# Start-up order of a convolution, attention and expert kernel, and the order of its second and third convolutions

**Trace summary.** One profiled execution on the slowest core, in us unless ns is written; L12 is line 12 of the kernel. 1 busy time (PEld: TensorE's weight loads), 2 busy tenths in 40 slices (PEclk: granted clock), 3 DMA queues, 4 the chain that ended last, 5 costly groups with the idle time before them and its releaser, 6 DMA issues.

```text
span 932.3 us, 15910 instructions
## 1 busy us (share of the span) xinstructions
PE 763.8 (82%) x5062; PEld 520.5 (56%) x5062; DVE 488.3 (52%) x1373; ACT 513.8 (55%) x923; POOL 285.2 (31%) x328
## 2 busy tenths in 40 slices
PE   0699999999999999999809588999683089999990
PEld 0244444444444445444409566887563089999990
DVE  0544355453554554544252477897666156665661
ACT  0477677677676776767520034665351166676760
POOL 3045100110110110030050122465455336666651
PEclk9999999999999999999855558999795589999996
DMA  9688348588686875754000480122221358787835
GB/s 228 174 214 184 72 147 258 185 252 236 185 264 208 254 234 167 235 135 102 15 22 1 154 337 13 38 35 29 26 37 27 112 153 214 205 214 209 205 49 175
DMA packets 81597, 139.97 MB, mean 150 GB/s; under 512 B 34460, under 2 KB 64486, under 8 KB 75410
## 3 DMA queue, kind: packets, MB, share of 16 engines
q1 hardware_dynamic: 58774, 83.00, 30.2%
q0 software_dynamic: 22752, 56.04, 24.5%
HBM read 105.41 MB, written 35.48 MB: 151 GB/s over the span
## 4 chain that ended last, share of the span: by engine, by line
PE 61%; issue 10%; POOL 9%; DMA 7%; DVE 5%; ACT 5%; SPq 2%; another core or an unknown queue 1%; POOLq 0%; DVEq 0%; ACTq 0%
PE ps L491 15%; PE ps L477 10%; PE ps L517 9%; POOL od L1167 4%; PE ps L590 4%; POOL xs L1159 3%; DMA od<-yo,xs 3%; PE ps L623 3%; PE ps L508 3%; PE ps L505 3%; PE ps L506 2%; PE ps L645 2%; PE ps L618 2%; PE ps L535 2%; DMA ws<-in_wreg 1%
## 5 line engine op out<-in xcount | busy, mean ns | idle before, releaser
L1222 DVE TENSOR_TENSOR Bl<-Bt,Bh 112x512 fp32r<-112x512 f32 x98 | 67.8, 692 | 140.6 <-ACT Bt L800 140.6
L491 PE MATMUL ps<-A,wr 60*48 60x512 f32 x1176 | 140.4, 608 | 0.2 <-issue 0.2
L1228 DVE SCALAR_TENSOR_TENSOR Ct<-ps,wr,A 112x512 f32<-112x512 f32 x98 | 70.9, 750 | 76.6 <-PE ps L508 76.6
L477 PE MATMUL ps<-xin,w 108*128 108x512 f32 x196 | 99.3, 629 | 6.4 <-DMA xin<-in_xh 6.4
L806 ACT ACTIVATE Dt<-Ct,wr 112x512 f32<-112x512 f32 x98 | 69.4, 722 | 49.1 <-DVE Ct L1228 49.0
L517 PE MATMUL ps<-Dt,w1p 112*96 112x256 f32 x392 | 94.4, 384 | 1.6 <-ACT Dt L806 1.6
L517 PEld LDWEIGHTS ps<-Dt,w1p 112*96 112x96 f32 x392 | 64.4, 165 | 42.6 <-issue 24.6
L1167 POOL DMA_INDIRECT od<-yo,xs x40 | 64.2, 1605 | 59.5 <-DVE yo L1564 52.8
L792 ACT ACTIVATE A<-ps,v 128x512 f32<-128x512 f32 x98 | 72.2, 790 | 17.6 <-PE ps L477 11.8
L491 PEld LDWEIGHTS ps<-A,wr 60*48 60x48 f32 x1176 | 37.1, 122 | 77.8 <-issue 77.8
L770 PE MATMUL ps<-w2r,hh 128*128 x240 | 73.0, 366 | 0.7 <-issue 0.2
(11 more groups left out here) (235 smaller groups left out, 1700.9 us busy)
## 6 DMA issues: line engine op xcount, KB each, us to landing
w1r<-w1d SPq DMA_DIRECT2D x20, 1155.0 KB
xin<-in_xh SPq DMA_DIRECT2D x49, 432.0 KB
w1d<-w1o POOLq DMA_DIRECT2D x8, 1155.0 KB, 5.7
w2d<-w2o POOLq DMA_DIRECT2D x8, 1152.0 KB, 5.8
w2r<-w2d SPq DMA_DIRECT2D x8, 1152.0 KB, 15.0
wr<-in_wreg SPq DMA_DIRECT2D x98, 72.8 KB
w1f<-in_ew POOLq DMA_DIRECT2D x8, 768.0 KB, 6.6
w1o<-in_ew POOLq DMA_DIRECT2D x8, 768.0 KB, 7.7
```

The costliest lines, as they stand in the source:

```text
L477: mm(ps[0:MR, k % 2, 0:N], w0[:, :], xin[:, gy, half, :], start=True, stop=True).then_inc(s_conv0, 1)
L491: last = mm(ps[c:c + GI, 2 + m, 0:N], wr[g * CG:g * CG + GA, gy, dy * MI + g * GI:dy * MI + (g + 1) * GI], A[g * CG:g * CG + GA, (k + m) % ...
L1222: ve.tensor_tensor(Bl[:, k % 2, :], Bt[:, k % 2, :], Bh[:, k % 2, :].bitcast(F32), ALU.subtract).then_inc(s_Bl, 1)
L1228: ve.scalar_tensor_tensor(Ct[:, k % 2, :].rearrange("p (r b) -> p r b", b=B), ps[0:MO, 4 + k % 2, 0:N].rearrange("p (r b) -> p r b", b=B), ...
```

**Old kernel.**

| item | value |
|---|---|
| time, median of 3 runs | 934.58 us (928.75 to 934.96) |
| profiled execution | 933.96 us, span 932.3 us, mean granted TensorE clock 0.888 |
| PE busy / ACT busy / DVE busy | 763.8 us (82%) / 513.8 us (55%) / 488.3 us (52%) |
| 0 to 40 us: PE busy, DMA share, rate | 10.55 us, 0.95, 224 GB/s |
| 108 to 170 us: PE busy, DMA share, rate | 58.01 of 62 us, 0.59, 180 GB/s |
| 410 to 470 us: PE busy, DMA share, rate | 51.24 of 60 us, 0.36, 77 GB/s |
| 470 us to the end: PE busy, granted clock | 342.73 of 462 us, 0.80 |

**Computes.**

```python
# x: (32, 3, 224, 224); conv(x, w, stride, pad); bn(x, s, b) = x * s + b, by channel; gelu is exact
x = gelu(bn(conv(x, w0, 1, 1), s0, b0))                  # 3 -> 12 channels
y = gelu(bn(depthwise3x3(x), sdw, bdw))                  # own weights in each of 7 x 7 regions
x = gelu(bn(pointwise(y), spw, bpw) + x)                 # own 12 x 12 weights in each region
x = gelu(bn(conv(x, w1, 4, 0), s1, b1))                  # first convolution after the regions, 48 channels
x = gelu(bn(conv(x, w2, 2, 0), s2, b2))                  # second
x = bn(conv(x, w3, 2, 0), s3, b3)                        # third: 192 channels, 7 x 7 tokens
h = concat(cls_tok, tokens)                              # (32, 50, 192)
k = (sin(freq * (sin(freq * (z @ w1.T + b1)) @ w2.T + b2)) @ w3.T + b3) * exp(-t * deltas)
h = h + fft_conv(layernorm(h), k) + layernorm(h) * bias
h = h + moe_block(layernorm(h))                          # 12-head attention, then 8 experts, top 2
```

**Modification.** The first transfers are put in another order. The head of pk (w0) and the tail of qk (what the filter needs) come first, then regions 0 and 1, the rest of pk, regions 2 and 3, the rest of qk and small constants, then regions 4 to 6. The GELU scales (v0) and the padding weights are issued by GpSimd's queue; GpSimd's first expert loads wait for the sixth conv0 product. The filter's exponentials, sines and products are placed around the first conv0 products, before the first depthwise product, and VectorE does them before it splits the first weights. In conv2 the loop over halves becomes the inner one. conv3 and the tokens run one region step later, and the waits for the constants move to where these are used.

```diff
--- before.py
+++ after.py
@@ -242,7 +242,7 @@
         s_w = [sem(f"s_wreg{g}") for g in range(G)]
         s_init = sem("s_init")
         s_v0, s_gap, s_pz = sem("s_v0"), sem("s_gap"), sem("s_pz")
-        s_wz = sem("s_wz")
+        s_wz, s_qf, s_pkr, s_decay = sem("s_wz"), sem("s_qf"), sem("s_pkr"), sem("s_decay")
         s_conv0, s_dw, s_pw, s_conv1, s_conv2, s_conv3 = (sem(n) for n in
             ("s_conv0", "s_dw", "s_pw", "s_conv1", "s_conv2", "s_conv3"))
         s_w0s, s_ws, s_Bl, s_ph = (sem(n) for n in ("s_w0s", "s_ws", "s_Bl", "s_ph"))
@@ -315,23 +315,20 @@
                                  hs[32 * (g % 4):32 * (g % 4) + B, g // 4, :].rearrange("b (o c) -> b o c", o=1)
                                  ).then_inc(s_hd, 16)
 
-            sp.dma_start(pk[:, :], pack).then_inc(s_pk, 16)
+            w0_end, f_start = PK["w1"][0], QK["k3"][0]
+            sp.dma_start(pk[:, 0:w0_end], pack[:, 0:w0_end]).then_inc(s_pk, 16)
+            sp.dma_start(qk[:, f_start:], qpack[:, f_start:]).then_inc(s_qf, 16)
             load_region(0, 0)
-            for g in range(2):
-                o, n = g * CG, PK["v"][0]
-                sp.dma_start(v0[o:o + GI, :], pack[g * GI:(g + 1) * GI, n:n + 4]).then_inc(s_v0, 16)
-                sp.dma_start(v0[o + GI:o + GA, :], pack[MI:MA, n:n + 4].rearrange("(s g c) n -> g s c n", s=2, g=2)[g]).then_inc(s_v0, 16)
-                sp.dma_start(v0[o + GA:o + CG, :], pack[0:CG - GA, n:n + 4]).then_inc(s_v0, 16)
-                sp.dma_start(w1p[o:o + GI, :], pack[g * GI:(g + 1) * GI, PK["w1"][0]:PK["w1"][0] + 4 * 96]).then_inc(s_gap, 16)
-            sp.dma_start(w1p[GI:CG, :], pack[MI:MI + CG - GI, PK["w1"][0]:PK["w1"][0] + 4 * 96]).then_inc(s_gap, 16)
-            sp.dma_start(wr[GA:CG], wreg[0:G, MI:MI + CG - GA].rearrange("g p n -> p g n")).then_inc(s_gap, 16)
-            sp.dma_start(ws[GI:CG], wreg[0:G, MI:MI + CG - GI, 3 * MI:].rearrange("g p n -> p g n")).then_inc(s_gap, 16)
-            sp.dma_start(qk[:, :], qpack).then_inc(s_const, 16)
+            load_region(1, 0)
+            sp.dma_start(pk[:, w0_end:], pack[:, w0_end:]).then_inc(s_pkr, 16)
+            for gy in range(2, 4):
+                load_region(gy, 0)
+            sp.dma_start(qk[:, 0:f_start], qpack[:, 0:f_start]).then_inc(s_const, 16)
             sp.dma_start(row[:, :], rows[0:1, :]).then_inc(s_const, 16)
             sp.dma_start(s3bc[:, :], s3.to_broadcast([128, D])).then_inc(s_const, 16)
             sp.dma_start(b3bc[:, :], b3.to_broadcast([128, D])).then_inc(s_const, 16)
             sp.dma_start(iot[:, :], iota).then_inc(s_const, 16)
-            for gy in range(1, G):
+            for gy in range(4, G):
                 load_region(gy, 0)
 
             sp.wait_ge(s_fdve, 15)
@@ -521,8 +518,8 @@
             def conv2(it):
 
                 pe.wait_ge(s_E, (it + 1) * G)
-                for half in range(2):
-                    for dy in range(2):
+                for dy in range(2):
+                    for half in range(2):
                         last = mm(ps[64 * half:64 * half + C2, 7, 0:G * 64], pkc("w2", 96, dy * C2, dy * C2 + C2),
                                   Et[:, :, half].rearrange("p g b (o d) -> p g (b o) d", d=2)[:, :, :, dy],
                                   start=(dy == 0), stop=(dy == 1))
@@ -537,22 +534,21 @@
                                   pkc("w3", 112, dy * D, dy * D + D), start=(dy == 0), stop=(dy == 1))
                 last.then_inc(s_conv3, 1)
 
+            pe.wait_ge(s_qf, 16)
+            mm(ps[0:16, 7, 0:TOK], qkc("f", 0, 16, 3), qkc("f", 16, 16 + TOK, 3), start=True, stop=True).then_inc(s_fpe, 1)
             pe.wait_ge(s_w0s, 2)
             conv0(0, 0)
-
-            pe.wait_ge(s_const, 16 * 5)
-            mm(ps[0:16, 7, 0:TOK], qkc("f", 0, 16, 3), qkc("f", 16, 16 + TOK, 3), start=True, stop=True).then_inc(s_fpe, 1)
+            pe.wait_ge(s_fact, 2)
+            mm(ps[0:16, 7, 64:64 + TOK], qkc("f", 66, 82, 16), fa[:, 5, :], start=True, stop=True).then_inc(s_fpe, 1)
             conv0(1, 0)
-            pe.wait_ge(s_fact, 1)
-            mm(ps[0:16, 7, 64:64 + TOK], qkc("f", 66, 82, 16), fa[:, 5, :], start=True, stop=True).then_inc(s_fpe, 1)
-            pe.wait_ge(s_gap, 16 * 5)
-            pe.wait_ge(s_pz, 1)
-            depthwise(0, 0)
-            pe.wait_ge(s_fact, 2)
+            pe.wait_ge(s_fact, 3)
             for h in range(2):
                 last = mm(ps[0:DC, 7, 128 + 64 * h:128 + 64 * h + TOK], qkc("w3", h * DC, h * DC + DC, 16), fa[:, 4, :],
                           start=True, stop=True)
             last.then_inc(s_fpe, 1)
+            pe.wait_ge(s_gap, 16 * 5)
+            pe.wait_ge(s_pz, 1)
+            depthwise(0, 0)
 
             def region(r):
 
@@ -562,13 +558,15 @@
                     conv0(k + 3, it)
                 if r >= 1:
                     conv1((r - 1) % G, (r - 1) // G)
-                if r % G == 1 and r > G:
+                if r % G == 2 and r > G:
                     conv3(it - 1)
                 pointwise(k, it)
                 pointwise(k + 1, it)
                 if r + 1 < G * G:
                     depthwise(k + 2, it)
                 if r % G == 0 and r:
+                    if r == G:
+                        pe.wait_ge(s_pkr, 16)
                     conv2(it - 1)
 
             for r in range(G * G):
@@ -576,6 +574,7 @@
             conv1(G - 1, G - 1)
             conv2(G - 1)
             conv3(G - 1)
+            pe.wait_ge(s_const, 16 * 5)
 
 
 
@@ -819,17 +818,17 @@
                               scale=pk[p, PK["v"][0] + 6:PK["v"][0] + 7], bias=pk[p, PK["v"][0] + 7:PK["v"][0] + 8])
                 last.then_inc(s_F, 1)
 
-            act.wait_ge(s_v0, 16 * 6)
-            gelu_conv0(0, 0)
-            gelu_conv0(1, 0)
-
+            act.wait_ge(s_decay, 1)
+            for h in range(2):
+                last = fn(kt[:, 1, h, :], qkc("t"), ACT.Exp, scale=kt[:, 0, 0, h:h + 1])
+            last.then_inc(s_fact, 1)
             act.wait_ge(s_fdve, 6)
             fn(fa[:, 5, :], fa[:, 3, :], ACT.Sin).then_inc(s_fact, 1)
             act.wait_ge(s_fdve, 12)
             fn(fa[:, 4, :], fa[:, 3, :], ACT.Sin).then_inc(s_fact, 1)
-            for h in range(2):
-                last = fn(kt[:, 1, h, :], qkc("t"), ACT.Exp, scale=kt[:, 0, 0, h:h + 1])
-            last.then_inc(s_fact, 1)
+            act.wait_ge(s_v0, 16 * 6)
+            gelu_conv0(0, 0)
+            gelu_conv0(1, 0)
             act.wait_ge(s_gap, 16 * 5)
 
             def region(gy, it, more=True):
@@ -846,7 +845,9 @@
                 gelu_region(k, it)
                 gelu_region(k + 1, it)
 
-            for gy in range(LEAD):
+            region(0, 0)
+            act.wait_ge(s_pkr, 16)
+            for gy in range(1, LEAD):
                 region(gy, 0)
             with act.Fori(0, G - 1) as it:
                 for gy in range(LEAD, G + LEAD):
@@ -986,6 +987,18 @@
             gp = nc.gpsimd
             gp.memset(nhalf[:, :], -0.5).then_inc(s_kt, 1)
             pool.wait_ge(s_kt, 1)
+            n = PK["v"][0]
+            for g in range(2):
+                o = g * CG
+                pool.dma_start(v0[o:o + GI, :], pack[g * GI:(g + 1) * GI, n:n + 4]).then_inc(s_v0, 16)
+                pool.dma_start(v0[o + GI:o + GA, :], pack[MI:MA, n:n + 4].rearrange("(s g c) n -> g s c n", s=2, g=2)[g]).then_inc(s_v0, 16)
+                pool.dma_start(v0[o + GA:o + CG, :], pack[0:CG - GA, n:n + 4]).then_inc(s_v0, 16)
+            pool.dma_start(wr[GA:CG], wreg[0:G, MI:MI + CG - GA].rearrange("g p n -> p g n")).then_inc(s_gap, 16)
+            pool.dma_start(ws[GI:CG], wreg[0:G, MI:MI + CG - GI, 3 * MI:].rearrange("g p n -> p g n")).then_inc(s_gap, 16)
+            n = PK["w1"][0]
+            for g in range(2):
+                pool.dma_start(w1p[g * CG:g * CG + GI, :], pack[g * GI:(g + 1) * GI, n:n + 4 * 96]).then_inc(s_gap, 16)
+            pool.dma_start(w1p[GI:CG, :], pack[MI:MI + CG - GI, n:n + 4 * 96]).then_inc(s_gap, 16)
 
             def load_half(n):
 
@@ -1042,6 +1055,7 @@
             gp.tensor_copy(tk[:, :, 1:], tki[:, 1:].unsqueeze(1).to_broadcast([1, NE, CAP // TS - 1]))
             gp.memset(tk[:, :, 0:1], -1.0)
             gp.tensor_copy(pidf[:, :], pidx[:, :]).then_inc(s_cons, 1)
+            pool.wait_ge(s_conv0, 6)
             for n in range(2):
                 load_half(n)
 
@@ -1265,25 +1279,20 @@
                     last = ve.tensor_tensor(hs[0:n, g, :], hs[0:n, g, :], b3bc[0:n, :], ALU.add)
                 last.then_inc(s_hs, 1)
 
+            dve.wait_ge(s_qf, 16)
+            for h in range(2):
+                last = ve.tensor_scalar(kt[:, 0, 0, h:h + 1], qkc("k3", 2 + h, 3 + h), -1.0, None, ALU.mult)
+            last.then_inc(s_decay, 1)
+            filter_sine(0)
+            ve.memset(A[:, :, 0:RS + 2:RS + 1, :], 0.0)
+            ve.memset(ps[32:CG, 2:4, :], 0.0).then_inc(s_pz, 1)
+            filter_sine(1)
+            ve.memset(Ft[:, :, :], 0.0)
```

(23 more changed lines are left out.)

**Estimate beforehand.** The prediction took the tower to be bound by TensorE, busy nearly all the time from 40 us on and idle for loads before. Its terms, 21 + 12 + 1 = 34 us off 934.6 us, gave 900.5 us, range 892 to 911 us.

**Effect.** Faster: a run takes 4.4% less time than it did.

The changed kernel takes 891.16 us (median of 10 runs, 883.1 to 896.63) against 932.11 us of the kernel before (median of 10, 926.41 to 934.96): 41 us less. The ratio is 0.9558, with a 95% interval of 0.9518 to 0.9598. Four of the ten runs (892.27 to 896.63 us) are slow ones, over 1.5% above the fastest execution of this kernel; the other six have a median of 889.5 us. The forecast was 900.5 us with a range of 892 to 911 us, so the time lies just under the range and the gain of 34 us was put too small. The profiled execution took 878.58 us, span 876.9 us.

The account below looks back on a forecast made before the run.

Parts of the forecast that it names:

- The start: Before the tower's steps: first GELU behind a depthwise product moves from 39.81 to near 18.5 us, 21 us off (16 to 25).
- the filter's sines: In the start, ahead of the first depthwise product: the filter's sines are done near 10.5 us.
- the two GELUs of the first convolution: In the start, behind the sines: GELU table and two GELUs of 0.78 us last until about 13.5 us.
- The wait ahead of the third convolution: TensorE's waits for conv2's GELU: six of seven go, 12 us, the product unchanged at 1.58 us; the last stays.
- The order of the second convolution: conv2 with alternating halves may save 0.2 us seven times, about 1 us.
- The rival, a slower time near 945 us,: Padding weights land near 40 us, expert loads stall regions (13 us), conv3's 12 us kept: about 945 us; slower by over 1%: 0.02.

**Why the prediction was right in its direction and too small in its size.**

The kernel was forecast to go from 934.6 to 900.5 us, 34 us less; it lost 41 us (932.11 to 891.16 us), which is just beyond the range's 892 us. The main cause of the measured outcome is in two nearly equal halves: the tower's steps begin 20.5 us sooner, and its rows of regions from the second on are shorter, by 3.9 us in most cases, of which 2.0 us are a wait of TensorE ahead of the third convolution and 1.6 us a clock that the wait had brought down.

**The start: right.** Forecast was 21 us off the first GELU behind a depthwise product (39.8 us); it moved to 19.3 us, 20.5 us off. The steps behind it follow without a pause, so the whole of it reached the end. The forecast named two causes, the expert loads that compete with the first transfers and the order of VectorE's work (the split of region 1's weights ahead of the filter), and single changes bear them out. With only the expert loads held back in the kernel before, region 1's weights landed at 21.0 us instead of 29.1 us and the GELU came at 32.1 us. So GpSimd's loads and SyncE's loads shared one supply. The Trainium skill says the same in "DMA: Bandwidth & Descriptors", section "Issuing engines are not separate DMA queues": transfers started by different engines end up on the same 16 DMA engines and interleave. By that rule the move of small loads to GpSimd's queue gives them no room of their own; the trace agrees, as their landing at 13.9 us in the changed kernel is also what the kernel before reaches (13.85 us) once the expert loads are held back. With only VectorE's program put back to its old order under the new transfers, the GELU came at 29.3 us: the order of the work is worth 10.0 us there. In the old start, moving the split of region 1's weights alone was worth 3.4 us, for the filter then waited for the small constants, until 25.1 us. Each shows its full worth only when the other is there as well. The filter's constants, which now come first, landed at 4.3 us; what their place among the transfers is worth by itself was not measured. The steps in between came about a microsecond later than forecast: the filter's sines done at 11.8 us (forecast near 10.5), the two GELUs of the first convolution done at 14.6 us (13.5), and level with them, at 14.6 us, VectorE's split of the weights with the padding.

**The wait ahead of the third convolution: right in its place, short in its size.** This is the step that failed. The forecast took six waits of 2.0 us, 12 us, held that the product itself moves unchanged at 1.58 us, and had no term for the clock behind the wait. What this term stands for measured 19.8 us instead of 12 us: 17.7 us in five rows and 2.1 us in the last. The waits are gone, as forecast. But the distance from one second convolution to the next fell from 61.1 to 57.3 us in four rows and from 59.6 to 57.3 us in one, 17.7 us in these five. Per row that is 2.0 us of wait and 0.3 us of the product (1.58 to 1.30 us in the chain of work: 0.12 us shorter, and 0.16 us of it now overlap the product ahead), and in four rows 1.6 us more: behind the 2.0 us of idle time the granted clock was 0.50 for about 3.4 us, 1.2 instead of 2.4 GHz, and every product there took longer. The Trainium skill, "TensorE: Matmul & The Clock Gate", section "What's actually happening", states that a gate lets through half or all of the clock by how busy TensorE has been; the trace agrees, with stretches at 0.50 and 1.00.

That the idle time does this, and not the transfers of 233 to 442 GB/s that ran in the same stretch, is shown twice. Of the four stretches at half the clock behind these waits in the trace before, two had no transfer at all (0 GB/s at 231.9 to 234.9 us and at 354.8 to 357.8 us). And it is shown by the kernel before with four idle-filling products ahead of the third convolution: it does more work, still waits for the same GELU, and its rows all take 59.6 us at a clock of 1.00 with transfers at 262 GB/s. Putting the third convolution back in the changed kernel brought the rows of 61.1 us back, and a time of 908.5 us; moving it alone in the kernel before gave rows of 57.3 us, and 906.5 us against 928.9 us. The clue stood in the trace before: the mean clock was 0.97 in each stretch of 60 us from 170 to 410 us and 1.00 from 108 to 170 us, where the first wait falls, and the third convolution's 2.39 us in the second row stood beside 1.58 us in the first. The forecast took the first row for all.

**The order of the second convolution: an error of 1 us.** Forecast were 0.2 us for each of seven. It takes 1.72 us in the old order and 1.71 us in the new, and putting the old order back in the changed kernel changed none of the five distances by more than 0.03 us. That the halves already overlapped was read rightly from the 1.79 us (eight products of 0.555 us lie in them); that something was left to gain was not.

**The rival, a slower time near 945 us,** rested on the padding weights landing near 40 us and on expert loads stalling the regions. The weights landed at 13.95 us, and TensorE had no wait for a transfer in the tower. Its 945 us is not added up from its terms: a first GELU behind a depthwise product 5.6 us later (padding weights at 40 us) and 13 us of stall, less 12 us, make 941 us.

**The sum.** From the first GELU to the last token add the tower took 428.4 us before and 408.4 us after. The 20.0 us are 17.7 us in the five rows, 2.1 us in the last, 1.7 us ahead of the first second convolution, less 1.4 us at the very end. The last two come from the clock's level at single products, which differs between executions of the same program: the seventh second convolution took 1.82 us at a clock of 1.00 in the profile before and 3.25 us at 0.50 in the one after, and it took 3.27 us in two kernels with its old order (the split of region 1's weights moved alone, the expert loads held back alone) and 1.78 us at 1.00 in one with its new order (the changed kernel without GpSimd's wait). Those 1.7 and 1.4 us are luck of the two profiled executions. With the 20.5 us of the start this makes 40.5 us, and the median of the times moved by 41.0 us. Against the forecast of 34 us that is 7.8 us more for the third convolution and 1.7 us of luck, less 0.5 us at the start, 1 us for the second convolution and 1.4 us at the end.

**What to carry to other kernels.**

A short wait on a TensorE that is otherwise never idle is to be priced by the distance between two like events on either side of it, not by the wait alone: here 2.0 us of wait cost 3.9 us. Look at several rounds of a loop, with their clock, and not at the first one. At a start, list what each first product needs in bytes and in instructions of every engine: order of transfers, order of work and foreign loads in the same engines hide one another, and one of them alone gave 3.4 or 7.7 of 20.5 us.

**What the runs showed that was not expected.**

- A TensorE idle for 2.00 us fell to half its clock in four of six rows, in the kernel before and again with the third convolution put back, and in five of six in the kernels with the split or the expert loads moved alone; in the other rows it kept the full clock. With 0.27 us idle it fell in none of six. Which of the 2.0 us waits bring it down was not settled.
- Work that only fills idle time made the tower 9.4 us shorter in the profiled execution, 6.2 us of it in the five rows (61.1 to 59.6 us in four of them).
- The stages behind the tower, the same program in all kernels, took between 449.2 and 464.7 us in ten profiles.
